# Layer-norm sums in four 32-column strips, raw latents, and weight column sums spread over the units

## The diff under test

The all-ones weight is cut to 32 columns. The four matmuls of a set write four strips of 32 partitions of one bank instead of adding up in all 128; every partition of a strip holds that strip's sum. When a group ends, `hand_over` has ScalarE copy the two banks of sums to SBUF (`SUM`) and the four latent banks, uncorrected, to `TMP`, which frees the latent banks. After the next group's first latent unit, `spread_sums` adds the strips with one fp32 matmul each for x and squares, by a 128 x 128 weight of ones; each sum is counted 32 times, hence the scale 1 / (32 D). The correction works in place in `TMP`. `group_end` is split in two, the second part two units later (`group_out`), and the last group ends behind the 17th query matmul. The column sums of the weight run unit by unit in group 0, and `own_means` moves from unit 1 to unit 6.

```diff
-        self.MSQ = at("MSQ", 512, F32, M2)
+        self.SUM = at("SUM", 1024, F32, M2)
...
+        self.ONF = at("ONF", 128, F32, C + 1024)
...
+        self.ones_f = DVE.do(lambda e: e.memset(self.ONF[:], 1.0))
...
+        def strip(b, i):
+            return self.PP[b // 2][32 * i:32 * i + 32, 512 * (b % 2):512 * (b % 2) + 512]
+
         def sum_unit(s, q):
+
             t, off = x_place(s, q)
             b = 4 + 2 * (s % 2)
             for i in range(4):
-                PE.do(lambda e, i=i: e.matmul(out=self.bk(b), lhsT=self.ONE[:], rhs=t[:, off + 512 * i:off + 512 * (i + 1)],
-                                              start=(q == 0 and i == 0), stop=(q == 7 and i == 3)),
-                      self.ones, *(self.free[b] if q == 0 else ()), tell=False)
+                tok = PE.do(lambda e, i=i: e.matmul(out=strip(b, i), lhsT=self.ONE[:, 0:32],
+                                                    rhs=t[:, off + 512 * i:off + 512 * (i + 1)], start=(q == 0), stop=(q == 7)),
+                            self.ones, *(self.free[b] if q == 0 else ()), tell=(i == 3 and q == 7))
+            return tok

         def sq_unit(s, q):
             b = 5 + 2 * (s % 2)
             n = 8 * s + q
             half = 2048 * (n % 2)
             for i in range(4):
-                tok = PE.do(lambda e, i=i: e.matmul(out=self.bk(b), lhsT=self.ONE[:],
+                tok = PE.do(lambda e, i=i: e.matmul(out=strip(b, i), lhsT=self.ONE[:, 0:32],
                                                     rhs=self.SQ[:, half + 512 * i:half + 512 * (i + 1)],
-                                                    start=(q == 0 and i == 0), stop=(q == 7 and i == 3)),
+                                                    start=(q == 0), stop=(q == 7)),
                             sq_tok[n], *(self.free[b] if q == 0 else ()), tell=(i == 3))
             sq_used[n] = tok
             return tok

-        def colsum():
+        def colsum(q):
             for fc in range(4):
-                for ic in range(32):
-                    col = 2048 * (ic // 4) + 512 * (ic % 4) + 128 * fc
-                    tok = PE.do(lambda e, fc=fc, ic=ic, col=col: e.matmul(
+                for i in range(4):
+                    col = 2048 * q + 512 * i + 128 * fc
+                    tok = PE.do(lambda e, fc=fc, i=i, col=col: e.matmul(
                         out=self.bk(7, fc, 1), lhsT=self.RING[:, col:col + 128], rhs=self.ONE[:, 0:1],
-                        start=(ic == 0), stop=(ic == 31)), tell=(ic == 31))
-            self.negcs = DVE.do(lambda e: e.tensor_scalar(out=self.st(4, 4), in0=self.bk(7, 0, 4), scalar1=-1.0,
-                                                          scalar2=None, op0=ALU.mult), tok)
-            self.free[7] = (self.negcs,)
+                        start=(q == 0 and fc == 0 and i == 0), stop=(q == 7 and i == 3), skip_group_check=True),
+                        self.ones, tell=(q == 7 and fc == 3 and i == 3))
+            if q == 7:
+                self.negcs = DVE.do(lambda e: e.tensor_scalar(out=self.st(4, 4), in0=self.bk(7, 0, 4), scalar1=-1.0,
+                                                              scalar2=None, op0=ALU.mult), tok)
+                self.free[7] = (self.negcs,)

         lat_done = []
         self.centred = self.mean_used = None
-
-        def group_end(s, st_tok):
+        raw, summed, spread = {}, {}, {}
+
+        def hand_over(s, sum_tok, sq_tok_):
+
+            b = 4 + 2 * (s % 2)
+            used = spread.get(s - 1)
+            for k, tok in ((0, sum_tok), (1, sq_tok_)):
+                summed[s, k] = ACT.do(lambda e, k=k: e.activation(out=self.SUM[:, 512 * k:512 * (k + 1)], in_=self.bk(b + k),
+                                                                  func=AF.Copy), tok, used)
+                if k == 0:
+                    for fc in range(4):
+                        raw[s, fc] = ACT.do(lambda e, fc=fc: e.activation(out=self.TMP[:, 512 * fc:512 * (fc + 1)], in_=self.bk(fc),
+                                                                          func=AF.Copy), kv_tok[s, 7], lat_done[-1] if lat_done else None)
+                        self.free[fc] = (raw[s, fc],)
+
+        def spread_sums(s):
+
+            b = 4 + 2 * (s % 2)
+            for k in range(2):
+                tok = PE.do(lambda e, k=k: e.matmul(out=self.bk(b + k), lhsT=self.ONF[:], rhs=self.SUM[:, 512 * k:512 * (k + 1)],
+                                                    start=True, stop=True), summed[s, k], self.ones_f, tell=(k == 1))
+            spread[s] = tok
+
+        def group_end(s):
+
             b = 4 + 2 * (s % 2)
             own = s < 2
             rs = self.RSTD[:, 512 * s:512 * (s + 1)] if own else self.RSO[:]
             busy = lat_done[-1] if lat_done else None
-            mean = DVE.do(lambda e: e.tensor_scalar(out=self.MEAN[:], in0=self.bk(b), scalar1=1.0 / D, scalar2=None,
-                                                    op0=ALU.mult), st_tok, busy, self.centred, self.mean_used)
+            mean = DVE.do(lambda e: e.tensor_scalar(out=self.MEAN[:], in0=self.bk(b), scalar1=1.0 / (32 * D), scalar2=None,
+                                                    op0=ALU.mult), spread[s], busy, self.centred, self.mean_used)
+            msq = DVE.do(lambda e: e.tensor_tensor(out=rs, in0=self.MEAN[:], in1=self.MEAN[:], op=ALU.mult), mean)
+            var = DVE.do(lambda e: e.scalar_tensor_tensor(out=rs, in0=self.bk(b + 1), scalar=1.0 / (32 * D), in1=rs,
+                                                          op0=ALU.mult, op1=ALU.subtract), msq)
+            self.free[b], self.free[b + 1] = (mean,), (var,)
             tmp = []
             for fc in range(4):
                 tmp.append(DVE.do(lambda e, fc=fc: e.scalar_tensor_tensor(
-                    out=self.TMP[:, 512 * fc:512 * (fc + 1)], in0=self.MEAN[:], scalar=self.st(4 + fc), in1=self.bk(fc),
-                    op0=ALU.mult, op1=ALU.add), mean, self.negcs, busy))
-                self.free[fc] = (tmp[-1],)
-            msq = DVE.do(lambda e: e.tensor_tensor(out=self.MSQ[:], in0=self.MEAN[:], in1=self.MEAN[:], op=ALU.mult), mean)
-            var = DVE.do(lambda e: e.scalar_tensor_tensor(out=rs, in0=self.bk(b + 1), scalar=1.0 / D, in1=self.MSQ[:],
-                                                          op0=ALU.mult, op1=ALU.subtract), msq)
-            self.free[b], self.free[b + 1] = (mean,), (var,)
+                    out=self.TMP[:, 512 * fc:512 * (fc + 1)], in0=self.MEAN[:], scalar=self.st(4 + fc),
+                    in1=self.TMP[:, 512 * fc:512 * (fc + 1)], op0=ALU.mult, op1=ALU.add), mean, self.negcs, raw[s, fc]))
+            return own, rs, mean, var, tmp
+
+        def group_out(s, own, rs, mean, var, tmp):
+
             std = ACT.do(lambda e: e.activation(out=rs, in_=rs, func=AF.Sqrt, bias=self.st(0)), var, self.eps)
             rstd = DVE.do(lambda e: e.reciprocal(out=rs, in_=rs), std)
...
                 kv_unit(s, q)
                 if s == 3:
                     self.next_unit(kv_tok[s, q])
-                sum_unit(s, q)
+                if s == 0:
+                    colsum(q)
+                if q == 0 and s > 0:
+                    spread_sums(s - 1)
+                    ended = group_end(s - 1)
+                if q == 2 and s > 0:
+                    group_out(s - 1, *ended)
+                sum_end = sum_unit(s, q)
                 if q > 0:
                     sq_unit(s, q - 1)
-                if q == 1 and s in (1, 2):
+                if q == 6 and s in (1, 2):
                     own_means(s - 1)
             tok = sq_unit(s, 7)
-            if s == 0:
-                colsum()
-            group_end(s, tok)
+            hand_over(s, sum_end, tok)
...
-        self.lat = lat_done[-1]
+
+        def last_group():
+            spread_sums(3)
+            group_out(3, *group_end(3))
+            self.lat = lat_done[-1]
+        self.last_group = last_group
...
         for h, banks in ((0, (4, 5)), (1, (2, 3))):
             for n in range(64):
                 self.q_mm(h, n, banks)
+                if h == 0 and n == 16:
+                    self.last_group()
         self.up()
```

More of the change, by code:

```diff
@@ L321, in group_end @@
                         in0=AP(self.XO, off, [[32768, 128], [512, 4], [1, 512]]),
-                        in1=AP(self.MEAN, 0, [[512, 128], [0, 4], [1, 512]]), op=ALU.subtract), mean, st_tok, sq_tok[8 * s + 7])
+                        in1=AP(self.MEAN, 0, [[512, 128], [0, 4], [1, 512]]), op=ALU.subtract), mean, spread[s], sq_tok[8 * s + 7])
                 self.rstd_own = rstd
```

## What the kernel has to compute

```python
def _layernorm(x, axis=-1, eps=1e-5):
    m = jnp.mean(x, axis=axis, keepdims=True)
    v = jnp.var(x, axis=axis, keepdims=True)
    return (x - m) / jnp.sqrt(v + eps)
...
q = (hidden_states @ Wq.T)...          # 32 heads of 128
kc = (hidden_states @ Wk_down.T)...    # 8 heads of 32: 256 columns
vc = (hidden_states @ Wv_down.T)...    # 8 heads of 32: 256 columns
...
x = x + _layernorm(_L0_attn_ref(_layernorm(x, axis=-1), ...), axis=-1)
x = x + _layernorm(_L0_ffn_ref(_layernorm(x, axis=-1), ...), axis=-1)
```

## Baseline

| | us |
|---|---|
| median of 3 executions (lowest to highest) | 1984.47 (1984.01 to 1984.48) |
| the profiled execution's own time | 1983.02 |
| span of its slowest core | 1981.5 |
| TensorE busy | 1908.8 (96%) |
| VectorE busy | 701.1 (35%) |
| ScalarE busy | 666.5 (34%) |

### Its profile

How to read it: one execution, slowest core, us unless ns; L and a number is a source line. 1 busy time by engine, 2 the same in 40 slices (tenths; PEclk the granted TensorE clock), 3 DMA queues, 4 the chain that set the end, 5 groups by cost and what they waited for, 6 DMA issues and landing times.

```text
span 1981.5 us, 30197 instructions; the slowest of 8 cores (1979.9 to 1981.5 us)
## 1 busy us (share of the span) xinstructions
PE 1908.8 (96%) x11448; PEld 971.0 (49%) x11448; DVE 701.1 (35%) x1480; ACT 666.5 (34%) x987; POOL 179.6 (9%) x282
## 2 busy tenths in 40 slices
PE   6999999999999999999899999999879999999996
PEld 2444455555555555555544444444445444444443
DVE  0673744444444444444410111112843122221066
ACT  2333366666666666665600000001541000000033
POOL 2101010000000000000000000001540100000000
PEclk9999999999999999999999999999879999999999
DMA  9966062333322233332265555444782644444335
GB/s 157 169 102 96 11 107 44 51 47 53 46 44 43 44 47 51 48 50 44 58 109 76 78 79 77 75 75 69 207 176 35 103 78 79 80 80 75 59 128 213
DMA packets 46219, 161.49 MB, mean 82 GB/s; under 512 B 5248, under 2 KB 7424, under 8 KB 46080
## 3 DMA queue, kind: packets, MB, share of 16 engines
q0 software_dynamic: 36576, 125.91, 40.8%
q1 hardware_dynamic: 9504, 33.66, 5.2%
HBM read 268.66 MB, written 16.78 MB: 144 GB/s over the span
## 4 chain that ended last, share of the span: by engine, by line
PE 87%; DMA 4%; DVE 4%; issue 2%; ACT 2%; POOL 1%; DVEq 0%; ACTq 0%; POOLq 0%; SPq 0%
PE ps L660 40%; PE ps L369 22%; PE ps L563 7%; PE ps L523 6%; PE ps L246 4%; DMA XO<-xt 3%; DMA STG<-xq 2%; PE ps L585 1%; PE ps L265 1%; PE ps L256 1%; PE ps L398 1%; ACT FU L936 1%; PE ps L449 1%; PE ps L851 1%; DVE STG L959 1%
## 5 line engine op out<-in xcount | busy, mean ns | idle before, releaser
L369 PE MATMUL ps<-XO,RING 128*128 128x512 bf16 x2048 | 540.0, 379 | 0.0
L536 ACT ACTIVATE PRB<-ps,ST 128x512 bf16<-128x512 f32 (+2 forms) x640 | 410.3, 644 | 271.8 <-PE ps L523 266.0
L660 PE MATMUL ps<-RING,X3T 128*128 128x512 bf16 x2048 | 460.5, 381 | 0.0
L660 PE MATMUL ps<-RING,AT 128*128 128x512 bf16 x2048 | 451.0, 382 | 0.0
L660 PEld LDWEIGHTS ps<-RING,AT 128*128 128x128 bf16 x2048 | 200.8, 99 | 239.5 <-issue 5.4
L660 PEld LDWEIGHTS ps<-RING,X3T 128*128 128x128 bf16 x2048 | 199.7, 98 | 234.1 <-issue 3.3
L369 PEld LDWEIGHTS ps<-XO,RING 128*128 128x128 bf16 x2048 | 194.0, 98 | 156.0
L563 PEld LDWEIGHTS ps<-KV,PRB 128*128 128x128 bf16 x2304 | 182.1, 98 | 146.7 <-issue 3.0
L563 PE MATMUL ps<-KV,PRB 128*128 128x129 bf16 x2304 | 235.8, 221 | 0.6 <-DVE PRB L547 0.5
L523 PE MATMUL ps<-QT,KV 128*128 128x512 bf16 (+3 forms) x768 | 229.2, 326 | 3.7 <-ACT PRB L536 2.1
L682 DVE BATCH_NORM_STATS2 BN<-AU 128x6 f32<-128x512 bf16 x64 | 44.2, 693 | 355.7 <-ACT AU L679 355.6
(11 more groups left out here) (120 smaller groups left out, 1276.8 us busy)
## 6 DMA issues: line engine op xcount, KB each, us to landing
RING<-wq POOLq DMA_DIRECT2D x64, 512.0 KB, 5.9
RING<-wo POOLq DMA_DIRECT2D x64, 512.0 KB, 5.8
RING<-wb POOLq DMA_DIRECT2D x64, 512.0 KB, 6.3
STG<-xq SPq DMA_DIRECT2D x32, 512.0 KB, 5.7
out<-OUT SPq DMA_DIRECT2D x17, 512.0 KB, 3.4
XO<-xt POOLq DMA_DIRECT2D x16, 512.0 KB, 24.6
XT<-xt POOLq DMA_DIRECT2D x16, 512.0 KB, 24.5
out<-STG SPq DMA_DIRECT2D x15, 512.0 KB, 3.1
```

The source lines that it names most:

```text
L369: tok = self.PE.do(lambda e: e.matmul(out=self.bk(banks[half]), lhsT=self.RING[:, col:col + 128], rhs=self.XO[:, 16384 * half + 512 * ic:1 ...
L536: self.exp_tok[J] = ACT.do(lambda e: e.activation(out=self.PRB[:, pb:pb + tot], in_=self.bk(J % 2, 0, tot), func=AF.Exp, bias=self.st(24 + ...
L660: ins = e.matmul(out=self.bk(b), lhsT=A[:, a:a + 128], rhs=self.RING[:, off + 512 * c:off + 512 * (c + 1)], start=(start and c == 0), stop ...
```

## Timing with the edit

The kernel now needs 0.92% less time.

The changed kernel took 1965.88 us (1964.73 to 1967.41, 4 runs), against 1984.24 us before (1982.86 to 1984.48, 4 runs): a ratio of 0.9908, 95% interval 0.9892 to 0.9924, 18.4 us faster. The profiled execution took 1966.68 us with a span of 1965.1 us on its slowest core, core 7; the other cores lie down to 1959.9 us.

The account below looks back on a forecast made before the run. TensorE was taken as the bound behind the first group's loads of x. Savings of 26 + 1.6 (sets behind the first group's last load) + 2.8 + 1.5 + 2, less 7 and 3, made 24 us: 1960 us, 1952 to 1971.

Parts of the forecast that it names:

- Strips, 26 us less 3 us for drains: First stage, TensorE: four strips side by side cut a set to 0.32 us, saving 26 us on 48 sets; drains cost 3.
- fp32 spreading, 7 us: Eight added fp32 matmuls of 512 columns on TensorE, priced between 2 and 7 us; 7 us was taken as cost.
- Column sums, 2.8 us: The 3.19 us between groups move into TensorE's wait for x, about 0.4 us left behind the last load: 2.8 us saved.
- Shorter group ends, 2 us: Two ScalarE copies starting before the squares' last sums leave waits of about 1.1 us at each group end: 2 us saved.
- the slow first unit, 1.5 us: The first unit after the column sums took 5.15 us instead of 3.45; most of that, 1.5 us, should come back.
- VectorE's chain per group, with 18 us of centring, still ends before TensorE needs it: First stage, each group: VectorE's work was claimed not to hold up TensorE; the sum has no term for it.
- what follows is TensorE's too: Behind the changed first stage TensorE was also taken as the bound; the 24 us saved were all on its path.
- The strongest way to the other side: Strips run one after another: 27 us fall away, spreading and drains stay, about 1988 us; chance of slower 0.07.

## Looking back

### Why the prediction was right, and which step failed

The kernel went from 1984.2 to 1965.9 us; the forecast was 1960 us, 1952 to 1971, and faster. The main cause of the gain is that the four strips of a set run side by side on TensorE, in a stretch where TensorE sets the pace. With the sums put back to full width alone, the kernel took 1981.4 us, about 3 us below before. The gain needs the raw latents beside it: with the strips kept and the latents corrected out of their banks as before, it took 1984.5 us, no gain at all, because TensorE then waited 21.9 us for VectorE at three group ends, and the granted clock fell behind the waits (0.59 behind one of 9.4 us). Another way to free those banks in time was not tried.

The terms of the sum, one by one:

- *Strips, 26 us less 3 us for drains.* In the chain a unit with its two sets fell from 3.45 + 0.86 + 0.86 to 3.56 + 0.33 + 0.22 us: 1.06 us on each of 24 units, 25.4 us with the drains in it. The guess of 0.32 us for a set was near. The Trainium skill ("TensorE: Matmul & The Clock Gate", "Part 3: Packing small matmuls — row/col tiling") gives a measured speedup of 2.38 for three column tiles and 3.07 for four row tiles at 512 columns. The trace has four column tiles: 2.6 for the first set (0.86 to 0.33), between these two figures, and 3.9 for the second (0.86 to 0.22), above both. The first set takes 0.11 us more than the second, and the latent unit behind them 0.11 us more than behind full-width sums. The Trainium skill ("TensorEngine Tiling (Array Packing)", "Tiling Modes", "Key Properties") states that a change of the tiling mode drains the engine. Both differences fit that, but no run separated the drain.
- *fp32 spreading, 7 us.* Two matmuls took 1.72 us; four groups make 6.9 us, at the upper end of the bounds.
- *Column sums, 2.8 us.* With them put back behind group 0 alone, the first key matmul, where the changed part ends, came 3.0 us later in the mean of cores 0 to 3, on two of them with a slowed latent unit in it.
- *Shorter group ends, 2 us, and the slow first unit, 1.5 us.* The wait fell from 1.87 to 0.91 us at each of three ends, 2.9 us, and the unit from 5.15 to 3.61 us on the slowest cores.
- *The step that failed: "VectorE's chain per group, with 18 us of centring, still ends before TensorE needs it".* The centring's length was read right, but the step asked only when the latents and the centred x are wanted, far later. It did not follow what the change put behind the centring: two small VectorE copies of the own group's means, which free the bank that the group after next begins its sums in. VectorE needs 38.5 us for an own group. Group 2 of the kernel before lasted 44.6 us by its chain and hid that; the new group 1 lasts 36.5 us. TensorE so waited 2.5 us at the start of groups 2 and 3, and on every core the latent unit behind one or both waits was slower: on core 7 it took 5.2 instead of 3.6 us, with a granted clock of 0.76, so partly at 1.2 GHz. With the copies put back to an earlier unit alone, the waits and the slow unit were gone and the kernel took 1957.1 us, 8.8 us less; at the first key matmul the difference was 7.4 us.

So the other terms together were too small by 4.6 us: without these waits the first key matmul came 28.6 us earlier than before the change (199.59 against 228.15), where 24 were forecast; 2.4 us of that are the strips and 0.9 us the group ends. With the waits it came 21.1 us earlier, so the two errors partly cancel, and that the time lies no further from 1960 us is luck. From there to the end the change lost another 2.9 us in the mean of eight cores, 1.0 us of it up to the output projection; with the copies early 1.6 us were lost there. That what follows is TensorE's too, and so keeps the whole gain, was thus not quite right. Spans of cores of one execution differ by 5 us there, and no run asked for the cause; it stays open. The strongest way to the other side, strips one after another, did not come true: a set would have stayed at 0.86 us.

### What to carry to other kernels

When TensorE's work in a stretch is cut, work out each other engine's time per turn of that stretch anew, and compare it with the new length of the turn: 38.5 us was hidden behind 44.6 and not behind 36.5. Then follow every buffer that an engine's last instruction in the turn frees; a copy of 0.15 us at the end of a long queue held a bank, and its place in the queue was worth 7.4 us at the end of the stretch. Here the strips without the raw latents were worth nothing, the rest of the change without the strips 3 us, and both together 18 us, so undoing each part by itself tells more than adding their prices.

### What the runs showed of the hardware

Four matmuls of 128 x 512 on four strips of 32 columns took 0.33 us as the first set behind full-width work and 0.22 us as the second, the time of one full-width matmul (0.86 us for four). An fp32 matmul of 128 x 512 took 0.86 us, as long as four in bf16. A wait of 2.5 us in TensorE, behind the 0.9 us wait shortly before it, was followed by a stretch with a granted clock of 0.76 on core 7 at group 3, but left the clock full at group 2 of the same core (1.00 from 104 to 138 us). A row of 128 one-column matmuls, without a wait behind it, was followed by a latent unit of 5.30 us instead of 3.6 on two of four cores.
